# Selecting matrix written on the chip, a turned first norm, new call orders and halved first loads in a decoder layer on eight cores

**Profile.** One profiled execution on the slowest core, in us unless ns is written; L12 is line 12 of the kernel. 1 busy time (PEld: TensorE's weight loads), 2 busy tenths in 40 slices (PEclk: granted clock), 3 DMA queues, 4 the chain that ended last, 5 costly groups with the idle time before them and its releaser, 6 DMA issues.

```text
span 49.5 us, 1601 instructions; the slowest of 8 cores (47.0 to 49.5 us)
## 1 busy us (share of the span) xinstructions
PE 41.3 (83%) x660; PEld 32.0 (65%) x660; DVE 20.0 (40%) x57; ACT 21.0 (42%) x68; POOL 10.1 (20%) x26
## 2 busy tenths in 40 slices
PE   1979229998999899999689979999999999999100
PEld 1309028958989689688479859588277658898000
DVE  1000041910059533251971632471992348024830
ACT  0902200506533879926226334886107700730600
POOL 5907006400299404040040000000300000300000
PEclk9999997555559999999999999999999999999997
DMA  0496771979576675676762750000000000000011
GB/s 0 84 278 77 279 255 51 304 241 255 152 314 192 241 222 208 215 294 261 172 251 89 222 215 0 0 7 0 13 7 0 0 0 0 0 13 0 0 53 53
DMA packets 2457, 6.22 MB, mean 126 GB/s; under 512 B 273, under 2 KB 1042, under 8 KB 2450
## 3 DMA queue, kind: packets, MB, share of 16 engines
q1 hardware_dynamic: 2162, 5.92, 39.2%
q10 hardware_dynamic: 288, 0.20, 1.2%
HBM read 5.99 MB, written 0.13 MB: 123 GB/s over the span
## 4 chain that ended last, share of the span: by engine, by line
PE 66%; DMA 10%; DVE 8%; ACT 7%; issue 3%; SPq 2%; ACTq 0%; DVEq 0%
DMA turns_in<-in_turns 10%; PE psum L574 9%; PE psum L711 8%; PE psum L728 7%; DVE MX L857 5%; PE psum L594 4%; PE psum L608 4%; PE psum L717 4%; PE psum L637 4%; PE psum L523 3%; PE psum L649 3%; PE psum L604 2%; ACT PT L372 2%; PE psum L668 2%; PE psum L532 2%
## 5 line engine op out<-in xcount | busy, mean ns | idle before, releaser
L574 PE MATMUL psum<-Qm,Km 32*128 32x128 f32 x64 | 6.3, 318 | 0.5 <-ACT MXT L366 0.4
L857 DVE TENSOR_REDUCE MX<-psum 128x16 f32<-128x1024 f32 x4 | 4.9, 1217 | 2.8 <-PE psum L574 2.8
L574 PEld LDWEIGHTS psum<-Qm,Km 32*128 32x128 f32 x64 | 5.1, 221 | 1.3 <-ACT MXT L366 1.1
L372 ACT ACTIVATE PT<-psum 128x512 f32<-128x512 f32 x8 | 4.5, 595 | 2.6 <-PE psum L608 2.6
L608 PE MATMUL psum<-MXT,turns_in 32*128 32x128 f32 x64 | 5.5, 328 | 0.0
L594 PE MATMUL psum<-Km,Qm 32*128 32x128 f32 x64 | 3.8, 332 | 1.8 <-DVE Qm L831 1.8
L608 PEld LDWEIGHTS psum<-MXT,turns_in 32*128 32x128 f32 x64 | 4.6, 219 | 0.0
L728 PEld LDWEIGHTS psum<-w,HT 128*32 128x32 f32 x128 | 3.5, 110 | 1.3 <-issue 1.3
L594 PEld LDWEIGHTS psum<-Km,Qm 32*128 32x128 f32 x64 | 2.9, 216 | 2.3 <-DVE Qm L831 2.2
L308 POOL TENSOR_TENSOR gdisp<-disp,gate 128x160 f32<-128x160 f32 x2 | 0.9, 457 | 16.3 <-DVE gate L918 16.3
L728 PE MATMUL psum<-w,HT 128*32 128x128 f32 x128 | 4.1, 273 | 0.0
(11 more groups left out here) (118 smaller groups left out, 79.2 us busy)
## 6 DMA issues: line engine op xcount, KB each, us to landing
w<-in_w SPq DMA_DIRECT2D x8, 512.0 KB, 4.4
b_rows<-in_b SPq DMA_DIRECT2D x1, 512.0 KB, 4.5
cross_in<-in_cross SPq DMA_DIRECT2D x1, 385.5 KB, 5.6
expert_in<-in_experts SPq DMA_DIRECT2D x1, 274.0 KB, 5.5
turns_in<-in_turns SPq DMA_DIRECT2D x1, 192.0 KB, 4.8
keys_in<-in_keys SPq DMA_DIRECT2D x1, 130.0 KB, 3.0
queries_in<-in_queries ACTq DMA_DIRECT2D x1, 128.0 KB, 3.1
values_in<-in_values SPq DMA_DIRECT2D x1, 128.0 KB, 2.9
```

Source lines behind the costliest of these rows:

```text
L372: S_.activation(PT[n][:, p, g:g + 2], banks[:, GROUPS * p + g:GROUPS * p + g + 2, HALF:], ACT.Exp, scale=SCALE).then_inc(e_ready, 1)
L574: return mm(bank(p, g)[:, HALF + P * b:HALF + P * b + P], heads_k(n, p, r, b), heads_q(n, p, r, b), start=False, stop=True, skip_group_che ...
L857: V.tensor_reduce(MX[:, p, :, 0:4], banks[:, GROUPS * p:GROUPS * p + GROUPS, 0:HALF].rearrange("p g (s k) -> p g s k", k=SEQ), AX.X, ALU.m ...
```

**Timings so far.**

| | before |
|---|---|
| time, three runs, us | 51.41, 54.26, 54.38 (median 54.26) |
| time of the profiled execution, us | 51.41 |
| span of its slowest core (core 2), us | 49.5, mean granted TensorE clock 0.926 |
| spans of the cores with a granted clock of 1.000, us | 48.9, 48.4, 48.5 |
| busy on the slowest core, us | PE 41.3 (83%), ACT 21.0 (42%), DVE 20.0 (40%), POOL 10.1 (20%) |
| chain that ended last | PE 66%, DMA 10%, DVE 8%, ACT 7%, issue 3%, SPq 2% |
| issue to landing, us | keys 3.0, queries 3.1, values 2.9, turns 4.8, cross 5.6, experts 5.5 |

**Computes.**

```python
def reference(x, ctx, Wqkv, Wout, Wq, bq, Wk, bk, Wv, bv, Wo, bo, Wr, W1, b1, W2, b2):   # x, ctx: (32, 64, 128)
    x = layernorm(x + self_attention(x, Wqkv, Wout))      # 16 heads of 8; softmax of exp(clip(s - max, -50, 50)) / (sum + 1e-6)
    x = layernorm(x + cross_attention(x, ctx, Wq, bq, Wk, bk, Wv, bv, Wo, bo))
    probs = softmax(x @ Wr)                               # 8 experts, the best 2 of a token, capacity 10 places per sequence and expert
    buf = dispatch(x, top2(probs), capacity=10)
    y = relu(buf @ W1[e] + b1[e]) @ W2[e] + b2[e]         # 128 -> 512 -> 128 for each expert e
    return layernorm(x + combine(y, probs))
```

**Patch.**

- `sel`, 128 x 256, is no longer loaded: a 128 x 4 matrix `pick` comes with the keys, and GpSimd copies each of its columns 64 times (`selectors`). The output matrix of A is a transfer of its own, of a third of the size.
- The keys and the queries are each loaded in two halves: the weights over SyncE's queue, the tokens over ScalarE's.
- In A the operands of the two matmuls of `Y` are exchanged, so `Y` is built turned. The squares are summed over the features by a matmul with a matrix of ones (`spread_squares`), the logarithm and the exponential are taken on 128 x 128, and one VectorE product writes `XT`. `turn_x`, its eviction and `XN[A]` are gone.
- GpSimd's clears come after its copies of the first tokens, in another order; two small constants are no longer written.
- The calls of all four compute engines are in new orders. Seven clock-keeping matmuls stand ahead of the first keys instead of five, and the one between the queries and the first scores is gone.

```diff
@@ -51,11 +51,10 @@
 
-MASKS = (("i", 2), ("j", 2))
+MASKS = (("i", 2), ("j", 2), ("pick", 4))
 KEYS = (("wk", D), ("x0", P)) + MASKS
 QUERIES = (("wq", D), ("x1", P))
 VALUES = (("ident", P), ("wv", D))
-TURNS = (("sel", 2 * P), ("wo", D))
 CROSS = (("ctx", TOK), ("wq", D), ("wk", D), ("wv", D), ("wo", D), ("bk", 1), ("bv", 1), ("bo", 1))
...
@@ -82,21 +81,22 @@
         values_in = sb("values_in", [P, width(VALUES)])
-        turns_in = sb("turns_in", [P, width(TURNS)])
+        wo_self = sb("wo_self", [P, D])
+        sel = sb("sel", [P, 2, P])
         cross_in = sb("cross_in", [P, width(CROSS)])
         expert_in = sb("expert_in", [P, width(EXPERTS)])
         w1 = sb("w1", [P, E, FF])
         w2 = sb("w2", [P, E, FJ, D])
         b1_rows = sb("b1_rows", [P, QUADS, FF])
-        kc, qc, vc, tc, cc, ec = (columns(parts) for parts in (KEYS, QUERIES, VALUES, TURNS, CROSS, EXPERTS))
+        kc, qc, vc, cc, ec = (columns(parts) for parts in (KEYS, QUERIES, VALUES, CROSS, EXPERTS))
         x = [keys_in[:, kc["x0"]], queries_in[:, qc["x1"]]]
         mask_i, mask_j = keys_in[:, kc["i"]], keys_in[:, kc["j"]]
         ident = values_in[:, vc["ident"]]
-        sel = turns_in[:, tc["sel"]].rearrange("p (b k) -> p b k", b=2)
+        pick = keys_in[:, kc["pick"]]
         wq = [queries_in[:, qc["wq"]], cross_in[:, cc["wq"]]]
         wk = [keys_in[:, kc["wk"]], cross_in[:, cc["wk"]]]
         wv = [values_in[:, vc["wv"]], cross_in[:, cc["wv"]]]
-        wo_in = [turns_in[:, tc["wo"]], cross_in[:, cc["wo"]]]
+        wo_in = [wo_self[:], cross_in[:, cc["wo"]]]
         context = cross_in[:, cc["ctx"]]
...
@@ -209,9 +209,10 @@
         def _(sp):
-            sp.dma_start(keys_in[:], t_in["keys"]).then_inc(keys_done_in, 16)
+            sp.dma_start(keys_in[:, 0:D], t_in["keys"][:, 0:D]).then_inc(keys_done_in, 16)
+            sp.dma_start(queries_in[:, 0:D], t_in["queries"][:, 0:D]).then_inc(queries_done_in, 16)
             sp.dma_start(values_in[:], t_in["values"]).then_inc(values_done_in, 16)
-            sp.dma_start(turns_in[:], t_in["turns"]).then_inc(turns_done_in, 16)
+            sp.dma_start(wo_self[:], t_in["wo"]).then_inc(wo_self_in, 16)
             sp.dma_start(cross_in[:], t_in["cross"]).then_inc(cross_done_in, 16)
...
@@ -241,33 +242,44 @@
             down_weights(3)
-            sp.wait_ge(xn_ready, 2 * PAIRS + 1)
+            sp.wait_ge(xn_ready, PAIRS + 1)
             sp.dma_start(out[0], XN[LAST][:, 0]).then_inc(out_done, 16)
             sp.wait_ge(out_done, 16 * PAIRS)
 
         @block.gpsimd
         def _(pool):
             V = nc.gpsimd
-            V.memset(eps_soft[:], SOFTMAX_EPS).then_inc(consts, 1)
-            V.memset(eps_norm[:], LN_EPS).then_inc(consts, 1)
-            V.memset(bq_first[:], 0.0).then_inc(bq_clear, 1)
-            V.memset(ones2[:], 0.0).then_inc(ones_set, 1)
-            V.memset(MX[:], 0.0).then_inc(cleared, 1)
-            V.memset(VB[A][:], 0.0).then_inc(cleared, 1)
+
+            def clear_query_bias():
+                V.memset(bq_first[:], 0.0).then_inc(bq_clear, 1)
+
+            def clear_sums():
+                V.memset(ones2[:], 0.0).then_inc(ones_set, 1)
+
+            def clear_maxima():
+                V.memset(MX[:], 0.0).then_inc(max_clear, 1)
+
+            def clear_self_values():
+                V.memset(VB[A][:], 0.0).then_inc(values_clear, 1)
 
             def constants():
-                V.memset(ones[:], 1.0).then_inc(consts, 1)
+                V.memset(ones[:], 1.0).then_inc(ones_filled, 1)
 
             def clear_cross_values():
-                V.memset(VB[B][:], 0.0).then_inc(cleared, 1)
+                V.memset(VB[B][:], 0.0).then_inc(values_clear, 1)
 
             def clear_experts():
-                V.memset(gdisp[:], 0.0).then_inc(cleared, 1)
-                V.memset(buf[:], 0.0).then_inc(cleared, 1)
+                V.memset(gdisp[:], 0.0).then_inc(experts_clear, 1)
+                V.memset(buf[:], 0.0).then_inc(experts_clear, 1)
+
+            def selectors():
+
+                pool.wait_ge(keys_done_in, 32)
+                V.tensor_copy(sel[:].rearrange("p b (s k) -> p (b s) k", k=SEQ), pick.unsqueeze(2).broadcast_to([P, 4, SEQ])).then_inc(sel_ready, 1)
 
             def twice_self(p):
 
-                pool.wait_ge(keys_done_in if p == 0 else queries_done_in, 16)
+                pool.wait_ge(keys_done_in if p == 0 else queries_done_in, 32)
                 V.tensor_copy(dup[A][:, 2 * p:2 * p + 2], x[p].rearrange("p (b k) -> p b k", b=2).unsqueeze(2).broadcast_to([P, 2, 2, SEQ])).then_inc(dup_self, 1)
...
@@ -302,24 +314,29 @@
 
-                pool.wait_ge(cleared, 4)
+                pool.wait_ge(experts_clear, 1)
                 pool.wait_ge(gate_ready, p + 1)
                 pool.wait_ge(disp_ready, p + 1)
                 V.tensor_tensor(gdisp[:, p, :, 0:PSLOT], disp[:, p],
                                 gate[:, p].unsqueeze(2).broadcast_to([P, E, PSLOT]), ALU.mult).then_inc(gdisp_ready, 1)
 
             twice_self(0)
+            twice_self(1)
+            clear_query_bias()
+            clear_self_values()
+            clear_maxima()
+            selectors()
+            clear_sums()
+            clear_cross_values()
+            mask_key_bias()
             constants()
-            twice_self(1)
-            mask_key_bias()
+            clip(0)
+            twice_cross()
             centring()
-            twice_cross()
-            clip(0)
-            clear_cross_values()
+            clip(1)
+            add_output_bias(0)
             clear_experts()
             cast_before()
-            clip(1)
-            add_output_bias(0)
             add_output_bias(1)
...
@@ -327,11 +344,12 @@
             S_ = nc.scalar
-            act.dma_start(queries_in[:], t_in["queries"]).then_inc(queries_done_in, 16)
+            act.dma_start(keys_in[:, D:], t_in["keys"][:, D:]).then_inc(keys_done_in, 16)
+            act.dma_start(queries_in[:, D:], t_in["queries"][:, D:]).then_inc(queries_done_in, 16)
             S_.preload_act_table_set("natural_log_exp_and_others")
 
             def keys_self(p):
-                act.wait_ge(keys_done_in, 16)
+                act.wait_ge(keys_done_in, 32)
                 act.wait_ge(k_done, p + 1)
...
@@ -387,25 +404,29 @@
                 act.wait_ge(y_done, 2 * n + p + 1)
-                S_.activation(SQ[:, p], Y_ps[p], ACT.Square, accum_out=SS[n][:, p]).then_inc(ss_ready, 1)
+                if n == A:
+                    S_.activation(SQ[:, p], Y_ps[p], ACT.Square).then_inc(ss_ready, 1)
+                else:
+                    S_.activation(SQ[:, p], Y_ps[p], ACT.Square, accum_out=SS[n][:, p]).then_inc(ss_ready, 1)
 
             def log_variance(n, p):
 
-                act.wait_ge(consts, 2)
                 if n == LAST:
                     act.wait_ge(mv_ready, p + 1)
                     S_.activation(LV[n][:, p], MV[:, p, 1:2], ACT.Ln, bias=LN_EPS).then_inc(lv_ready, 1)
+                elif n == A:
+                    act.wait_ge(var_done, p + 1)
+                    S_.activation(LVT[:, p], VAR_ps[p], ACT.Ln, scale=1.0 / D, bias=LN_EPS).then_inc(lv_ready, 1)
                 else:
                     act.wait_ge(ss_ready, 2 * n + p + 1)
                     S_.activation(LV[n][:, p], SS[n][:, p], ACT.Ln, scale=1.0 / D, bias=LN_EPS).then_inc(lv_ready, 1)
 
             def one_over_sigma(n, p):
                 act.wait_ge(lv_ready, 2 * n + p + 1)
-                S_.activation(RS[n][:, p], LV[n][:, p], ACT.Exp, scale=-0.5).then_inc(rs_ready, 1)
-
-            def turned_x(p):
-                act.wait_ge(xt_done, p + 1)
-                S_.activation(XT[:, p], XT_ps[p], ACT.Copy).then_inc(xt_ready, 1)
+                if n == A:
+                    S_.activation(RST[:, p], LVT[:, p], ACT.Exp, scale=-0.5).then_inc(rs_ready, 1)
+                else:
+                    S_.activation(RS[n][:, p], LV[n][:, p], ACT.Exp, scale=-0.5).then_inc(rs_ready, 1)
 
...
@@ -444,22 +465,20 @@
             one_over_sigma(A, 0)
+            log_sums(A, 1)
+            invert(A, 1)
             values(B)
-            log_sums(A, 1)
-            turned_x(0)
-            invert(A, 1)
+            router()
             squares(A, 1)
+            head_router()
             log_variance(A, 1)
             one_over_sigma(A, 1)
-            turned_x(1)
-            router()
             turned_max(B, 0)
-            head_router()
             exponentials(B, 0, 0)
             exponentials(B, 0, 1)
             log_sums(B, 0)
+            invert(B, 0)
             turned_max(B, 1)
-            invert(B, 0)
             exponentials(B, 1, 0)
...
@@ -467,24 +486,24 @@
             invert(B, 1)
+            dispatched(0)
             router_exponentials(0)
-            dispatched(0)
             squares(B, 1)
             log_variance(B, 1)
             one_over_sigma(B, 1)
+            turned_hidden(0, 0)
+            router_exponentials(1)
+            dispatched(1)
```

(163 more changed lines are left out.)

2 lines of the change are left out of this document (removed).

**After the run.** Faster: a run takes 7.2% less time than it did.

| | before | after |
|---|---|---|
| time, median of 12 runs each, us | 53.90 (51.14 to 54.93) | 48.52 (47.49 to 49.92) |
| ratio after / before | | 0.928, 95% interval 0.923 to 0.934 |
| profiled execution, us | 51.41 | 48.62 |
| its slowest core, us | 49.5 (core 2) | 46.8 (core 1) |
| median span of the eight cores, us | 48.5 | 45.3 |

The kernel is 7.2% faster by the ratio and 10% by the medians. Ratios are formed without the executions in which a core or a die ran late; medians and ranges hold all of them. The profiled execution of before, 51.41 us, is one of its four shortest; that of after, 48.62 us, lies beside its median.

What follows compares the result with a forecast made beforehand. The prediction took the front to be bound by a wait, not work: 1.7 + 0.6 + 0.4 + 0.3 = 3.0 us less, giving 48.4 from the profiled 51.41 us or 51.3 from the median 54.26; it took 49.3 us, range 47.0 to 51.9.

Steps and rivals of the forecast that it cites:

- The wait behind the turns transfer: Front: with the turns transfer out of the first masked queries' way, first scores start 1.7 us earlier, near 5.4 us.
- The clock: TensorE, 7.4 to 14.9 us: granted clock halved after an idle stretch; if it holds, 0.6 us less was counted.
- The clip beside GpSimd's memset: First clip, 1.34 us beside a GpSimd memset that now comes earlier: 0.4 us of it frees the second row maximum.
- Turned norm and new orders: A 0.33 us transpose and an eviction traded for a matmul and wider logarithms: 0.3 us less with new orders.
- The expert stage bound by TensorE: Expert stage: it stays bound by TensorE, with no term in the sum.
- The rival: GpSimd's later clears delay maxima or selectors, TensorE idles, half clock lasts into cross attention: about 54 us; slower 0.04.

**Why the prediction was right, and where its steps missed.**

The main cause of the gain is the front of TensorE, up to the second maximum of the self attention, and two small edits carry it: VectorE takes the first masked queries ahead of the output moments, and seven instead of five clock-keeping matmuls bridge the time to the first keys, with the one behind the queries left out. Put alone into the kernel before, these two gave a ratio of 0.929 (0.914 to 0.945); the whole change gave 0.928 (0.923 to 0.934). The prediction was 49.3 us (47.0 to 51.9) and faster with a chance of 0.86; the median is 48.52 us. It foresaw that the front would shrink, but two of its terms were mis-sized and one was not there.

- **The wait behind the turns transfer, 1.7 us.** VectorE stood behind the transfer that brought the selecting matrix and the output matrix, and TensorE's first scores stood behind VectorE. Mechanism right. Size off: the start was read from core 2, at 7.12 us, and was to move to 5.4 us. Over the eight cores the first scores moved from 6.97 to 5.80 us in the median, 1.2 us. In the kernel before with the two edits alone they began at 5.54, so the other new parts of the front seem to give 0.26 us back. The halved loads may be a part of that: with keys and queries loaded whole the changed kernel began its scores at 5.66 us. The ScalarE queue's half of the queries, issued at 1.16 us, took 2.2 to 3.8 us to land; the whole queries of before, issued at 0.73 us, took 2.9 to 3.6. The Trainium skill, "DMA: Bandwidth & Descriptors", section "Issuing engines are not separate DMA queues", says that transfers of several issuing engines interleave on the same 16 DMA engines. The trace agrees in so far as the split over two queues made the queries no earlier: they were complete at 5.00 us at the latest, before at 4.30.

- **The clock, 0.6 us.** This is the step that failed most. TensorE had run at half rate ahead of and in its first real work. The prediction took the cores with a granted clock of 1.000 as cores that ran at the full rate, and credited only the 0.6 us by which the longest of them was shorter. They didn't: on core 0 of before, granted clock 1.000, the value products took 1.71 us, twice the 0.89 us of the full rate; so it was, fully or in part, on seven of eight cores. From the first scores to the first eviction of the maxima the median core took 4.36 us before and 2.88 us after: the term is 1.5 us. An experiment took it by itself: the kernel before with two more clock-keeping matmuls ahead of the keys and five ahead of the scores, the scores as late as ever, had no slow core, and its mark at the second maxima came at 14.41 us instead of 15.91. Since the time is that of the slowest core, removing the slow stretches also removes the late cores: the latest mark of before was at 17.02 us, that of the two edits together at 13.16.

- **What holds the rate down.** TensorE's work ahead of the first scores has two holes in the kernel before. The first lies ahead of the keys: the five clock-keeping matmuls end at 3.35 us and the keys' matmul begins at 3.47 to 4.12. It goes with a late rise of the clock: of the sixteen cores of the kernel before and of the same with VectorE's new order alone, the eight that were idle there for 0.54 to 0.99 us came to the full clock at 8.05 us or later; of the eight with 0.39 us or less seven did so at 4.40 to 5.49 and one at 10.83. The second lies ahead of the scores, 0.8 to 2.2 us on six cores of the kernel before. It goes with a fall back to half: Over all the profiled kernels the clock fell in the front on four cores, each in or soon after an idle stretch of 1.73 to 2.51 us, but it did not fall on three others with 1.69, 1.70 and 2.00.

- **What the edits did to it.** Seven clock-keeping matmuls without the early scores left the second hole and gained nothing (ratio 1.048, 1.028 to 1.068, from a single execution): one core fell to a granted clock of 0.50 for nearly seven microseconds. VectorE's order without the seven left the first and four cores with slow scores, 0.959 (0.946 to 0.972). The changed kernel with the five and one clock-keeping matmuls of before lost about two of its seven per cent, 0.950 (0.937 to 0.963). The Trainium skill, "TensorE: Matmul & The Clock Gate", "Part 1: The HAM clock gate", states that the throttled state is the default and activity releases it. The traces agree: the first seven clock-keeping matmuls took 3.17 us at half rate, and five of the same put ahead of the scores took 1.24 us on a core that had the full rate by then. That the two edits bring the rate up is shown by the runs; that they do it through the holes is read from these rows and not proven.

- **The clip beside GpSimd's memset, 0.4 us.** Not there. The 1.34 us clip was a feature of core 2, whose exponentials were late because of the half rate, so that the memset began first (14.02 against 14.13 us). On core 4 the clip began 0.24 us ahead of the memset and took 0.46 us. From the first to the second eviction of the maxima the five cores of before that ran this stretch at the full rate took 4.43 to 4.44 us, and all eight of after 4.42 to 4.43. So this term belonged to the half rate, as no core at the full rate shows it. The Trainium skill, "SBUF — State Buffer", section "Who interferes with whom", describes the port pair that VectorE and GpSimd share as an exclusive lock for which the later one waits; the clip that started second, 1.34 us against 0.46, agrees.

- **Turned norm and new orders, 0.3 us.** Right in direction, a little small: 0.5 us on the median core from the second maximum of the self attention to the end (32.56 and 32.09 us). On one core followed through, 0.2 us of it lie ahead of the first row maximum of the cross attention, which no longer waits on VectorE behind the scaling of the second pair's rows, and 0.2 us ahead of the expert matmuls. The time doesn't resolve it: the two edits without it reach the same ratio, their front is 0.25 us earlier (12.93 against 13.18), and the interval of their ratio is 1.5% wide to either side. The norm was not run apart from the orders.

- **The expert stage bound by TensorE.** Right: 11.11 us from its first matmul to the last statistics, before and after.

- **The rival**, maxima or selectors late behind GpSimd's clears: not seen. On core 1 of the changed kernel the maxima were cleared and the selectors copied by 6.92 us, ahead of the first row maximum at 8.27; and from the first scores to the first eviction of the maxima six of its cores took 2.87 to 2.88 us, as the one full-rate core of before did.

That the sum came out is in part luck. The wrong sizes nearly cancelled, 1.7 + 0.6 + 0.4 + 0.3 = 3.0 against 1.2 + 1.5 + 0 + 0.5 = 3.2 on the median core. The ratio says 0.072 x 51.41 = 3.7 us, more than the median core shows, as the time is that of the slowest core.

**What to carry to other kernels.**

Look for the rate of TensorE in the durations of equal matmuls at different times and on all cores, not in the granted clock alone; a short stretch at half rate on one of eight cores sets the time of the kernel. Matmuls that keep the clock have to cover the hole up to the next real work, and what waits behind that work has to be early too: here bridging only the first hole brought nothing. Matmuls put ahead of real work also delay it where its inputs come early. In an engine that works in order, put what waits for a late transfer behind what TensorE waits for.

**What the runs showed that was not expected.**

The granted clock reads 1.00 in stretches that ran at half rate. Core 1 of the changed kernel and core 2 of the kernel before spent the same microsecond on value products at half rate; the windows (columns as above) show 1.00 and 0.50:

```profile
9.00:10.00 1.00, 1.00 (x6) 1.00 (x6) 0.58 (x2) 0.00 (x0) 0.00 (x0) 1.00 1.06 266
```

```profile
9.00:10.00 1.00, 1.00 (x7) 1.00 (x7) 1.00 (x3) 0.63 (x2) 0.19 (x1) 0.50 0.88 336
```

Core 2 had run its scores at the full rate, 0.73 us, before it fell; core 1 had not yet reached it. The trace's own records of the clock explain it: on every core they begin with the first rise to full, and a stretch without a record is averaged as 1.00. The first record of core 1 is at 9.99 us; on core 0 of the kernel before, with a granted clock of 1.000 for the whole span, it is at 12.74 us. The durations agree: on core 2 of the changed kernel the first record is at 6.62 us, and the scores that began at 5.75 took 1.12 us, between the 1.24 of half and the 0.73 of full rate. So the granted clock shows a fall and not the rate that has yet to come. Holes are also not the whole account. In the changed kernel cores 1 and 5 both worked without a break up to 4.63 us and began the queries' matmul at 4.76 and 4.81; the hole ahead of the scores was 0.17 us on core 1 and 0.37 us on core 5. Yet core 5 ran its scores in 0.73 us, and core 1 took 1.24 us and stayed at half rate until 9.99 us. What decided between them stays open.
